# DLRM interaction tower: 17 of the 27 gram columns share slots of z, and layer 1 has 5 chunks of pairs in place of 7

## The chip, the cores and the metric

The kernel runs on one core of a Trainium2 chip. The time is the device time of one execution, in microseconds (us), from the first to the last instruction of that core with what lies around them. Three executions of the kernel before gave 159.77, 163.63 and 163.54 us; their median is 163.54 us.

## The reference

For each of 512 samples, 26 rows are looked up in 26 embedding tables (1000 to 125000 rows of 128 fp32 values), and with the sample's own vector `r_bottom_output` they make 27 features of 128 values. All dot products of two different features are taken (351 pairs); they and the bottom vector go through three dense layers:

```python
e = jnp.stack([tbl_0[ids[:, 0]], ..., tbl_25[ids[:, 25]]], axis=1)      # 512 x 26 x 128
all_emb = jnp.concatenate([r_bottom_output[:, None, :], e], axis=1)     # 512 x 27 x 128
gram = jnp.einsum('bfd,bgd->bfg', all_emb, all_emb)
z = gram[:, _TRIU_I, _TRIU_J]                                           # 351 pairs, i < j
h = jnp.concatenate([z, r_bottom_output], axis=1)                       # 512 x 479
h = jnp.maximum(h @ W_top1 + b_top1, 0.0)                               # 512 x 512
h = jnp.maximum(h @ W_top2 + b_top2, 0.0)                               # 512 x 256
y = h @ W_top3                                                          # 512 x 1
```

## The kernel before, in words

The 512 samples are four tiles of 128. The kernel's engines run in parallel, each through its own list of instructions; one list `WORK` (made by `order_of_work`, line 80) sets the order on the tensor, vector and scalar engines, and semaphores join them.

**Features.** Eight tables of 1000 rows (`ONE_HOT`) are looked up by matmuls: the table is split in a high and a low fp32r part (`table_hi` by the scalar engine, L550; `table_lo` by the vector engine, L482), one-hot matrices of 125x512 are made from the ids (L472 and L475 on the vector engine, L558 and L561 on the scalar engine), and the tensor engine multiplies them (L654, L658). The other 18 tables are gathered by 70 indirect DMAs that GpSimd issues (L378), and the tensor engine transposes them (L636). Each such product is a "fill" of one of four PSUM banks; it adds 1 to the semaphore `filled`, and the scalar or vector engine empties it into `feat` (L407). Both the next one-hot matrices (vector engine) and the emptying (scalar engine) wait for `filled`. Until the first gram the scalar engine empties every fill.

**Pairs.** For each tile there are two rounds of 16 samples in each of four 32-partition quadrants j (`CLASSES` = 4): `gram(t, r)` (L673) multiplies 64 samples' features by themselves into `gram_ps`. `empty_gram` (L421 to L436) then copies gram values into `z`, quadrant by quadrant: the source quadrant j (samples) and the destination quadrant c (the gram columns g with g mod 4 = c), 7, 7, 7 or 6 columns of 16 samples each. The vector engine does j = 0 and 1, the scalar engine j = 2 and 3, 8 copies each, side by side. `z` has 7 chunks of 128 rows: row 32c + f holds feature f against the chunk's column in that class, so each pair stands in it twice and the weight of one copy is zero. The scalar engine then rounds `z` to `z_hi` (L593), the vector engine makes `z_lo` (L512).

**Layers.** `layer1(t)` is 3 x 7 matmuls of 128x512 (L702, L703, L706: high x high, low x high, high x low; in tile 3 each is two of 256 columns), after `bottom_product(t)`, two matmul records of L679 that open the sum in `h1_ps`. `w1` is loaded in pieces of two chunks (four pieces, `W1_PIECES`) and split by the scalar engine (L566) and the vector engine (L488) between the last fills before gram 0 (`W1_AFTER`, L119). Layer 2 turns `h1` (L642, emptied at L415 and L418), then L717 to L732, and L540 ends a tile.

**Order around the change.** In tile 0 both gram halves stand together, then the transposes of the rest of tile 1, then `bottom[0]`, then `layer1[0]` (L95). In tiles 1 to 3 it is gram round 0, turn, bias, bottom product, gram round 1, layer 2 of the tile before (L97). At the start the tensor engine runs 24 transposes of the identity (`warm_up`, L736).

## Time and profile before

| | |
|---|---|
| runs of the kernel before | 159.77, 163.63, 163.54 us, median 163.54 us |
| the profiled execution's own time | 160.93 us |
| span from its first to its last instruction | 159.0 us |
| instructions | 3536 |
| mean granted clock of the tensor engine | 0.818 of full speed |
| busy: PE, PEld, DVE, ACT, POOL | 68%, 53%, 53%, 50%, 46% |
| moved by DMA | 14.85 MB |

PE is the tensor engine's matmuls, PEld its weight loads, DVE the vector engine, ACT the scalar engine, POOL GpSimd, SP the queue that issues the direct DMAs. "L673" is line 673 of the kernel. In a row of the timeline the columns are the start, the time it took (both us), the engine, the line, the operation with its tensors (out<-in) and shape, how many instructions the row holds, and in brackets how long the engine was idle before it and what ended that. "issue" is a time in which an engine waited for nothing that the profile shows; "remote" and "another core or an unknown queue" are waits that ended by an event whose source the profile could not name.

### The profile page before, as it was taken

Reading aid. Unit: us, or ns where it says so; the run is one execution under the profiler, and the core shown is the slowest. Engines: PE = TensorE matmul, PEld = TensorE weight load, DVE = VectorE, ACT = ScalarE, POOL = GpSimd, SP = SyncE. Lnnn points to the kernel's source line nnn. Section 1 sums busy time; section 2 is a strip of 40 time slices with the busy share of each in tenths; the row PEclk is TensorE's granted clock in tenths of the full one; section 3 lists DMA queues with packets and bytes.
Section 4 is the critical chain, followed back from the end, with each engine's and each line's share of the span. In section 5 each row is a group of like instructions: output and inputs, shape, how many; then the busy total and the mean of one; then the engine's idle time right before and its main releaser. Section 6 shows DMA issues by size and latency. Waiting matters only on the chain.

```text
span 159.0 us, 3536 instructions
## 1 busy us (share of the span) xinstructions
PE 108.6 (68%) x1453; PEld 85.0 (53%) x1453; DVE 84.2 (53%) x220; ACT 79.3 (50%) x155; POOL 72.5 (46%) x78
## 2 busy tenths in 40 slices
PE   6489705931000079995796358894999998978794
PEld 6476503710000047873585156683497877867793
DVE  2499119100000499949997029864567269166623
ACT  3099219000000499969999028741745197058220
POOL 4787778777772287756737714774000000000000
PEclk9959975595555556999699858998579999999999
DMA  4999999761221027481349210221000000000000
GB/s 59 296 272 259 260 250 248 144 179 54 60 52 33 2 54 189 164 317 41 101 144 282 54 37 16 53 47 36 4 4 0 4 6 0 4 4 4 0 0 1
DMA packets 6764, 14.85 MB, mean 93 GB/s; under 512 B 1943, under 2 KB 2584, under 8 KB 6749
## 3 DMA queue, kind: packets, MB, share of 16 engines
q1 hardware_dynamic: 4508, 10.04, 23.7%
q0 software_dynamic: 2240, 4.59, 11.3%
q8 instruction: 11, 0.18, 0.5%
q14 instruction: 5, 0.03, 0.1%
HBM read 14.62 MB, written 0.00 MB: 92 GB/s over the span
## 4 chain that ended last, share of the span: by engine, by line
ACT 29%; PE 25%; another core or an unknown queue 21%; issue 14%; DVE 9%; ACTq 0%; DVEq 0%
DVE z L435 8%; ACT distance L558 6%; PE gram_ps L673 6%; ACT feat L407 6%; ACT one_hot L561 6%; ACT table_hi L550 4%; PE h_ps L702 4%; PE h_ps L703 4%; PE h_ps L706 4%; ACT z_hi L593 2%; ACT w_hi L566 2%; PE h_ps L679 1%; ACT z L435 1%; PE fill_ps L642 1%
## 5 line engine op out<-in xcount | busy, mean ns | idle before, releaser
L378 POOL DMA_INDIRECT rows_sb<-tbl,ids_sb x70 | 71.6, 1023 | 36.3 <-issue 19.8
L472 DVE TENSOR_SCALAR_CACHE_REDUCE one_hot<-ids_spread_sb,row_number 125x512 fp32r<-125x512 int32 (+1 forms) x50 | 33.5, 720 | 39.0 <-remote 34.8
L654 PE MATMUL fill_ps<-one_hot,table_hi 125*128 125x512 f32 (+1 forms) x72 | 25.4, 491 | 21.6 <-DVE one_hot L472 14.8
L407 ACT COPY feat<-fill_ps 128x512 f32<-128x512 f32 (+2 forms) x24 | 19.1, 837 | 36.1 <-remote 36.0
L654 PEld LDWEIGHTS fill_ps<-one_hot,table_hi 125*128 125x128 f32 x72 | 15.3, 235 | 29.3 <-ACT feat L407 14.1
L435 DVE COPY z<-gram_ps 27x112 f32<-27x112 f32 x64 | 16.8, 262 | 13.5 <-PE gram_ps L673 12.8
L435 ACT COPY z<-gram_ps 27x112 f32<-27x112 f32 x64 | 15.5, 242 | 13.6 <-PE gram_ps L673 12.8
L658 PE MATMUL fill_ps<-one_hot,table_lo 125*128 125x512 f32 (+1 forms) x72 | 19.9, 421 | 1.8 <-issue 1.7
L673 PE MATMUL gram_ps<-feat 128*27 128x27 f32 x1024 | 14.0, 206 | 8.9 <-issue 7.2
L673 PEld LDWEIGHTS gram_ps<-feat 128*27 128x27 f32 x1024 | 11.9, 119 | 13.3 <-issue 12.1
L658 PEld LDWEIGHTS fill_ps<-one_hot,table_lo 125*128 125x128 f32 x72 | 15.2, 220 | 4.6 <-issue 1.2
L636 PE MATMUL fill_ps<-identity,rows_sb 128*128 128x128 f32 x70 | 11.1, 289 | 8.5 <-issue 8.3
L636 PEld LDWEIGHTS fill_ps<-identity,rows_sb 128*128 128x128 f32 x70 | 8.9, 149 | 11.2 <-issue 9.9
L702 PE MATMUL h_ps<-w_hi,z_hi 128*128 128x512 f32 (+1 forms) x28 | 10.4, 379 | 2.0 <-ACT z_hi L593 2.0
L561 ACT ACTIVATE one_hot<-distance,one 125x512 fp32r<-125x512 bf16 (+1 forms) x16 | 11.4, 710 | 0.5
L558 ACT ACTIVATE distance<-ids_spread_sb,minus_row 125x512 bf16<-125x512 int32 (+1 forms) x16 | 11.4, 714 | 0.2
L550 ACT CAST table_hi<-raw_sb 125x1024 fp32r<-125x1024 f32 x8 | 8.7, 1082 | 5.7 <-DMA raw_sb<-tbl 5.5
L703 PE MATMUL h_ps<-w_lo,z_hi 128*128 128x512 f32 (+1 forms) x28 | 9.9, 364 | 0.0
L482 DVE TENSOR_TENSOR table_lo<-raw_sb,table_hi 125x1024 fp32r<-125x1024 f32 x8 | 9.8, 1220 | 0.1
L600 ACT ACTIVATE h<-h_ps 64x512 f32<-64x512 f32 (+1 forms) x4 | 2.2, 540 | 13.9 <-PE h_ps L706 13.9
L702 PEld LDWEIGHTS h_ps<-w_hi,z_hi 128*128 128x128 f32 x28 | 5.3, 190 | 3.7 <-issue 2.2
L521 DVE TENSOR_SCALAR h<-h_ps 64x512 f32<-64x512 f32 (+1 forms) x4 | 2.5, 617 | 8.8 <-PE h_ps L706 8.8
(63 smaller groups left out, 119.4 us busy)
## 6 DMA issues: line engine op xcount, KB each, us to landing
raw_sb<-tbl SPq DMA_DIRECT2D x8, 448.0 KB
ids_spread_sb<-ids_by_table SPq DMA_DIRECT2D x9, 256.0 KB
rows_sb<-tbl,ids_sb POOLq DMA_INDIRECT x70, 2.7
raw_sb<-w SPq DMA_DIRECT2D x2, 512.0 KB
h<-w SPq DMA_DIRECT2D x1, 512.0 KB
w_sb<-w SPq DMA_DIRECT2D x1, 512.0 KB
h<-tbl SPq DMA_DIRECT2D x1, 448.0 KB
raw_sb<-tbl SPq DMA_DIRECT2D x8, 52.0 KB
```

The lines of the kernel that those rows point to most:

```text
L378: pool.indirect_dma_start(rows_sb[:, t % 2, i, :], None, tables[f], bass.IndirectOffsetOnAxis(ap=ids_sb[:, t, f:f + 1], axis=0),).then_inc ...
L407: copy_on(engine)(dst, src).then_inc(emptied[engine], 1)
L435: last = copy_on(engine)(dst, src.rearrange("f s g -> f g s"))
L472: nc.vector.tensor_scalar(chunk, ids_looked_up(n), this_row, 0.0, ALU.is_equal, ALU.add, accum_out=hits[0:SPREAD, n, c:c + 1]).then_inc(on ...
L558: nc.scalar.activation(like_ids(away, n), ids_looked_up(n), ACT.Abs, bias=minus_row[0:SPREAD, c:c + 1]).then_inc(distance_ready, 1)
L561: nc.scalar.activation(one_hot_chunk(n, c), away, ACT.Relu, bias=one[0:SPREAD], scale=-1.0).then_inc(one_hot_by_scalar_ready, 1)
L636: last = nc.tensor.transpose(bank[:, at * P:(at + 1) * P], rows_sb[:, t % 2, i], identity[:])
L654: nc.tensor.matmul(into, table_hi[0:SPREAD, m % 2, c], one_hot_chunk(m, c), start=(c == 0), stop=False)
L658: last = nc.tensor.matmul(into, table_lo[0:SPREAD, m % 2, c], one_hot_chunk(m, c), start=False, stop=(c == CHUNKS - 1))
L673: last = nc.tensor.matmul(gram_ps[CLASS * j:CLASS * j + FEATURES, s, 0:FEATURES], e, e, start=True, stop=True)
L702: nc.tensor.matmul(into, z_hi[:, t % 2, g], w1_hi[:, g, columns], start=False, stop=False)
L703: nc.tensor.matmul(into, z_hi[:, t % 2, g], w1_lo[:, g, columns], start=False, stop=False)
```

## The change

The gram matrix is symmetric, so 351 pairs need 351 rows of `z`, where 7 chunks hold 7 x 4 x 27. The first 17 columns (`FOLDED`) are folded: in the destination quadrants 0 and 1 the rows of column m that lie in a window of 8 after m are taken from column m, and the other rows from column m + 9, so two columns share a slot. The last ten columns go to quadrants 2 and 3 as before. This makes 5 chunks (`Z_CHUNKS`) in place of 7. The parts are:

- `empty_gram`: for each round the scalar engine makes 8 folded copies ("under", 64 elements for each partition: 4 columns of 16 samples) and 4 plain ones (80 elements); the vector engine makes 4 plain copies (80 elements) and 8 predicated copies ("over", `copy_predicated` under `fold_mask`, 80 or 64 elements) on top of the folded ones. Each of these 24 instructions raises a semaphore. The scalar engine waits ahead of its fifth folded copy for the vector engine's four plain ones, and ahead of each pair of plain copies for the predicated ones of that quadrant; the vector engine waits ahead of each pair of predicated copies for the scalar engine's two folded ones.
- `layer1`: 3 x 5 matmuls in place of 3 x 7 in each tile; `z`, `z_hi`, `z_lo` and the pairs' part of `w1` have 5 chunks in place of 7; `w1` has three pieces in place of four, and the split of one full piece falls away.
- the order in tile 0: `bottom[0]` stands between the two gram halves.
- the start: one iota on GpSimd and four small vector instructions make the mask; 43 matmuls of one column (`SHORT_WARM_UP`) stand ahead of the 24 transposes.

```diff
--- before.py
+++ after.py
@@ -58,7 +58,14 @@
 CLASSES = 4
 CLASS = P // CLASSES
 ROUNDS = 2
-Z_CHUNKS = -(-FEATURES // CLASSES)
+FOLDED = 17
+FOLD_SLOTS = 2
+WINDOW = FOLDED // 2
+PLAIN_SLOTS = CLASSES - FOLD_SLOTS
+Z_CHUNKS = -(-(WINDOW + 1) // FOLD_SLOTS)
+OVER = [range(q, WINDOW + 1, FOLD_SLOTS) for q in range(FOLD_SLOTS)]
+UNDER = ([range(q + WINDOW + 1, FOLDED, FOLD_SLOTS) for q in range(FOLD_SLOTS)] +
+         [range(FOLDED + q, FEATURES, PLAIN_SLOTS) for q in range(PLAIN_SLOTS)])
 
 W1_PIECE = 2
 W1_PIECES = -(-Z_CHUNKS // W1_PIECE)
@@ -70,6 +77,7 @@
 RAW_BUFFERS = 5
 IDS_BUFFERS = 4
 WARM_UP = 24
+SHORT_WARM_UP = 43
 
 
 def group(t, k):
@@ -92,7 +100,7 @@
         items += [look_up] + between[n:n + 1]
 
 
-    items += gram[0] + g[1][2:] + [bottom[0], layer1[0], late]
+    items += [gram[0][0], bottom[0], gram[0][1]] + g[1][2:] + [layer1[0], late]
     for t in range(1, TILES):
         items += [gram[t][0], turn[t - 1], bias[t - 1], bottom[t], gram[t][1], layer2[t - 1]]
         if t == 1:
@@ -109,6 +117,11 @@
             [("table", LATE)])
 
 
+def by_fold(i, m):
+
+    return m if m < i <= m + WINDOW else m + WINDOW + 1
+
+
 STAGES = ("layer1", "turn", "layer2", "bias", "bottom_product")
 WORK = order_of_work()
 LOADS = order_of_loads()
@@ -116,7 +129,7 @@
 TURNS = [w for w in WORK if w[0] == "turn"]
 BEFORE_GRAM = sum(w in FILLS for w in WORK[:WORK.index(("gram", 0, 0))])
 
-W1_AFTER = [FILLS.index(("one_hot", len(ONE_HOT) - n)) for n in (3, 2, 2, 1)]
+W1_AFTER = [FILLS.index(("one_hot", len(ONE_HOT) - n)) for n in (2, 2, 1)]
 
 
 def emptied_by(n):
...
@@ -367,6 +389,8 @@
             pool.affine_select(out=identity[:], in_=identity[:], compare_op=ALU.not_equal, fill=1.0, base=0,
                                pattern=[[-1, P]], channel_multiplier=1).then_inc(identity_ready, 1)
             pool.memset(one[:], 1.0).then_inc(one_ready, 1)
+            pool.iota(fold_step[:], pattern=[[-FOLD_SLOTS, Z_CHUNKS], [0, CLASS // ROUNDS]], base=0,
+                      channel_multiplier=1).then_inc(fold_step_ready, 1)
             pool.wait_ge(ids_loaded, 16)
             for t in range(TILES):
                 for k in range(len(GROUPS)):
@@ -424,16 +448,55 @@
             if t >= 1:
                 eng.wait_ge(z_hi_ready, ROUNDS * (t - 1) + r + 1)
                 eng.wait_ge(z_lo_ready, ROUNDS * (t - 1) + r + 1)
-            samples = slice(r * CLASS // ROUNDS, (r + 1) * CLASS // ROUNDS)
-            for j in range(CLASSES):
-                if j // 2 != engine:
-                    continue
-                for c in range(CLASSES):
-                    chunks = len(range(c, FEATURES, CLASSES))
-                    src = gram_ps[CLASS * j:CLASS * j + FEATURES, samples, c:FEATURES:CLASSES]
-                    dst = z[CLASS * c:CLASS * c + FEATURES, 0:chunks, j, r]
-                    last = copy_on(engine)(dst, src.rearrange("f s g -> f g s"))
-            last.then_inc(z_ready[engine], 1)
+            if engine == 1:
+                for j, c in folds():
+                    if (j, c) == (CLASSES // 2, 0) and PLAIN_SLOTS:
+                        eng.wait_ge(z_by_vector, (len(folds()) + len(plains())) * (ROUNDS * t + r) + len(plains()))
+                    under(nc.scalar, j, c, r).then_inc(z_by_scalar, 1)
+                for j, c in plains():
+                    if c == FOLD_SLOTS:
+                        eng.wait_ge(z_by_vector, (len(folds()) + len(plains())) * (ROUNDS * t + r) + len(plains()) +
+                                    FOLD_SLOTS * (j + 1))
+                    under(nc.scalar, j, c, r).then_inc(z_by_scalar, 1)
+                return
+            for j, c in plains():
+                under(nc.vector, CLASSES - 1 - j, c, r).then_inc(z_by_vector, 1)
+            for j, c in folds():
+                if c == 0:
+                    eng.wait_ge(z_by_scalar, (len(folds()) + len(plains())) * (ROUNDS * t + r) + FOLD_SLOTS * (j + 1))
+                over(j, c, r).then_inc(z_by_vector, 1)
+
+        def folds():
+
+            return [(j, c) for j in range(CLASSES) for c in range(FOLD_SLOTS)]
+
+        def plains():
+
+            return [(j, c) for j in range(CLASSES // 2) for c in range(FOLD_SLOTS, CLASSES)]
+
+        def under(engine, j, c, r):
+
+            copy = nc.scalar.copy if engine is nc.scalar else nc.vector.tensor_copy
+            src = gram_ps[CLASS * j:CLASS * j + FEATURES, in_round(r), UNDER[c].start:FEATURES:UNDER[c].step]
+            dst = z[CLASS * c:CLASS * c + FEATURES, 0:len(UNDER[c]), j, r]
+            return copy(dst, src.rearrange("f s g -> f g s")[:, 0:len(UNDER[c])])
+
+        def over(j, c, r):
+
+            count = len(OVER[c])
+            src = gram_ps[CLASS * j:CLASS * j + FEATURES, in_round(r), OVER[c].start:FEATURES:OVER[c].step]
+            dst = z[CLASS * c:CLASS * c + FEATURES, 0:count, j, r]
+            return nc.vector.copy_predicated(dst, fold_mask[CLASS * c:CLASS * c + FEATURES, 0:count],
+                                             src.rearrange("f s g -> f g s")[:, 0:count])
+
+        def in_round(r):
+
+            return slice(r * CLASS // ROUNDS, (r + 1) * CLASS // ROUNDS)
+
+        def wait_z_copied(eng, rounds):
+
+            for copied in (z_by_vector, z_by_scalar):
+                eng.wait_ge(copied, (len(folds()) + len(plains())) * rounds)
 
         def layer1_parts(t):
 
@@ -457,7 +520,21 @@
             nc.vector.memset(z[:], 1.0).then_inc(z_preset, 1)
             dve.wait_ge(iota_ready, 1)
             nc.vector.tensor_copy(row_number[:], row_number_i[:]).then_inc(row_number_ready, 1)
+            dve.wait_ge(fold_step_ready, 1)
+            for c in range(FOLD_SLOTS):
+                rows = slice(CLASS * c, CLASS * (c + 1))
+                middle = (CLASS + 1) * c + (WINDOW + 1) / 2
+                nc.vector.tensor_scalar(fold_away[rows], fold_step[rows], -middle, None,
+                                        ALU.add).then_inc(fold_away_ready, 1)
+            folded = slice(0, CLASS * FOLD_SLOTS)
+            dve.wait_ge(fold_away_ready, FOLD_SLOTS)
+            nc.vector.tensor_tensor(fold_square[folded], fold_away[folded], fold_away[folded],
+                                    ALU.mult).then_inc(fold_square_ready, 1)
+            dve.wait_ge(fold_square_ready, 1)
+            nc.vector.tensor_scalar(fold_mask[folded], fold_square[folded], WINDOW * WINDOW / 4, None,
+                                    ALU.is_lt).then_inc(fold_mask_ready, 1)
             dve.wait_ge(row_number_ready, 1)
+            dve.wait_ge(fold_mask_ready, 1)
 
             def make_one_hot(n):
 
@@ -586,8 +663,7 @@
                     if t == 0 and r == 0:
                         act.wait_ge(z_preset, 1)
                     empty_gram(act, 1, t, r)
-                    act.wait_ge(z_ready[0], ROUNDS * t + r + 1)
-                    act.wait_ge(z_ready[1], ROUNDS * t + r + 1)
+                    wait_z_copied(act, ROUNDS * t + r + 1)
                     if t >= 2:
                         act.wait_ge(layer1_done, t - 1)
                     nc.scalar.copy(round_of(z_hi[:, t % 2], r), z[:, :, :, r]).then_inc(z_hi_ready, 1)
@@ -664,9 +740,7 @@
                 if r == 0:
                     all_emptied(needed_by(t))
                 if t >= 1:
-                    for engine in (0, 1):
-
-                        pe.wait_ge(z_ready[engine], ROUNDS * (t - 1) + r + 1)
+                    wait_z_copied(pe, ROUNDS * (t - 1) + r + 1)
                 for s in range(r * CLASS // ROUNDS, (r + 1) * CLASS // ROUNDS):
                     for j in range(CLASSES):
                         e = feat[:, TILES * (CLASS * j + s) + t, :]
@@ -690,8 +764,7 @@
             def layer1(t):
 
                 if t == LAST:
-                    for engine in (0, 1):
-                        pe.wait_ge(z_ready[engine], ROUNDS * (t + 1))
+                    wait_z_copied(pe, ROUNDS * (t + 1))
                     bottom_product_part(t, *layer1_parts(t)[1])
                 if t == 0:
                     pe.wait_ge(w1_lo_ready, W1_PIECES)
@@ -737,6 +810,8 @@
 
 
                 pe.wait_ge(identity_ready, 1)
+                for _ in range(SHORT_WARM_UP):
+                    nc.tensor.matmul(h1_ps[0:CLASS, 0:1], identity[:, 0:CLASS], identity[:, 0:1], start=True, stop=True)
                 for _ in range(WARM_UP):
                     nc.tensor.transpose(h1_ps[:, 0:P], identity[:], identity[:])
 
@@ -777,10 +852,22 @@
     pair = np.zeros((FEATURES, FEATURES), np.int64)
     pair[np.triu_indices(FEATURES, k=1)] = np.arange(FEATURES * (FEATURES - 1) // 2)
     pairs = np.zeros((P, Z_CHUNKS + 1, HIDDEN1), w1.dtype)
-    for j in range(FEATURES):
-        for i in range(j):
-            lo, hi = sorted((POSITIONS[i], POSITIONS[j]))
-            pairs[CLASS * (j % CLASSES) + i, j // CLASSES] = w1[pair[lo, hi]]
+    placed = set()
+
+    def place(i, j, q, g):
+        lo, hi = sorted((POSITIONS[i], POSITIONS[j]))
+        if i != j and (lo, hi) not in placed:
+            placed.add((lo, hi))
+            pairs[CLASS * q + i, g] = w1[pair[lo, hi]]
+
+    for i in range(FEATURES):
+        for q in range(CLASSES):
+            for g in range(Z_CHUNKS):
+                if q >= FOLD_SLOTS and g < len(UNDER[q]):
+                    place(i, UNDER[q][g], q, g)
+                elif q < FOLD_SLOTS and i < FOLDED and g < len(OVER[q]) and by_fold(i, OVER[q][g]) < FOLDED:
+                    place(i, by_fold(i, OVER[q][g]), q, g)
+    assert len(placed) == FEATURES * (FEATURES - 1) // 2
     pairs[FEATURES, 0] = np.asarray(inputs["b_top1"])
     pairs[:, Z_CHUNKS] = w1[w1.shape[0] - D:]
 
```

## Rows read from the trace of the kernel before

**Rows 1.** The page: busy time of each engine, and the last chain by engine

```profile
PE 108.6 (68%) x1453; PEld 85.0 (53%) x1453; DVE 84.2 (53%) x220; ACT 79.3 (50%) x155; POOL 72.5 (46%) x78
...
ACT 29%; PE 25%; another core or an unknown queue 21%; issue 14%; DVE 9%; ACTq 0%; DVEq 0%
```

**Rows 2.** Waits: who waited for whom, us in total, times, longest us

```profile
ACT feat L407 <- remote: 36.0, 4, 26.1
DVE one_hot L472 <- remote: 34.8, 3, 25.7
...
PEld gram_ps L673 <- issue: 12.1, 16, 1.5
```

**Rows 3.** Timeline of PE, 12 to 60 us

```profile
18.41 0.60 PE L636 MATMUL fill_ps<-identity,rows_sb 128*128 128x128 f32 x4
25.19 2.04 PE L654 MATMUL fill_ps<-one_hot,table_hi 125*128 125x512 f32 x4 [6.18 <-issue]
...
56.15 2.05 PE L654 MATMUL fill_ps<-one_hot,table_hi 125*128 125x512 f32 x4 [11.58 <-DVE one_hot L472]
```

**Rows 4.** Timeline of ACT, the same stretch

```profile
23.07 1.17 ACT L407 COPY feat<-fill_ps 128x512 f32<-128x512 f32 x1 [6.13 <-remote]
...
54.02 1.17 ACT L407 COPY feat<-fill_ps 128x512 f32<-128x512 f32 x1 [26.05 <-remote]
```

**Rows 5.** Timeline of PE, the first gram round

```profile
86.60 0.56 PE L673 MATMUL gram_ps<-feat 128*27 128x27 f32 x44 [0.91 <-ACT feat L407]
...
93.42 2.48 PE L673 MATMUL gram_ps<-feat 128*27 128x27 f32 x190 [1.10 <-issue]
```

**Rows 6.** Timeline of all engines, tile 0, 94 to 101 us

```profile
94.51 4.41 DVE L435 COPY z<-gram_ps 27x112 f32<-27x112 f32 x16 [6.89 <-PE gram_ps L673]
...
96.73 0.57 ACT L593 CAST z_hi<-z 128x448 fp32r<-128x448 f32 x1 [0.22 <-DVE z L435]
...
97.43 1.17 PE L679 MATMUL h_ps<-w_bottom,feat 128*128 128x512 f32 x2
...
100.14 0.47 PE L702 MATMUL h_ps<-w_hi,z_hi 128*128 128x512 f32 x1 [1.53 <-ACT z_hi L593]
```

**Rows 7.** Timeline of DVE, tiles 1 and 2

```profile
117.12 2.19 DVE L435 COPY z<-gram_ps 27x112 f32<-27x112 f32 x8 [1.30 <-PE gram_ps L673]
...
127.11 2.19 DVE L435 COPY z<-gram_ps 27x112 f32<-27x112 f32 x8 [0.53 <-PE gram_ps L673]
...
131.22 2.18 DVE L435 COPY z<-gram_ps 27x112 f32<-27x112 f32 x8
```

**Rows 8.** Groups by line and shape: count | busy us, mean ns of one | idle before

```profile
L435 DVE COPY z<-gram_ps 27x112 f32<-27x112 f32 x48 | 12.7, 265 | 13.3 <-PE gram_ps L673 12.8
...
L435 DVE COPY z<-gram_ps 27x96 f32<-27x96 f32 x16 | 4.0, 252 | 0.2
...
L435 ACT COPY z<-gram_ps 27x112 f32<-27x112 f32 x48 | 11.8, 246 | 13.4 <-PE gram_ps L673 12.8
...
L418 DVE TENSOR_TENSOR one_hot<-fill_ps,one_hot 128x256 fp32r<-128x256 f32 x2 | 0.8, 425 | 0.6 <-ACT one_hot L415 0.6
```

**Rows 9.** Timeline of PE, layer 1 of tile 1

```profile
124.11 1.75 PE L706 MATMUL h_ps<-w_hi,z_lo 128*128 128x512 f32 x7
```

**Rows 10.** Chain of waits (start us, us, what), layer 1 of tile 3

```profile
153.28 0.84 PE gram_ps L706 x7
```

**Rows 11.** Timeline of ACT and DVE, split of w1

```profile
83.77 1.06 ACT L566 CAST w_hi<-raw_sb 128x1024 fp32r<-128x1024 f32 x1
...
85.06 1.22 DVE L488 TENSOR_TENSOR w_lo<-raw_sb,w_hi 128x1024 fp32r<-128x1024 f32 x1
```

**Rows 12.** Timeline of PE and DVE, the start

```profile
1.45 4.38 PE L741 MATMUL h_ps<-identity 128*128 128x128 f32 x24 [1.45 <-POOL identity L367]
8.47 1.08 PE L630 MATMUL fill_ps<-identity,bottom_sb 128*128 128x128 f32 x4 [2.63 <-issue]
...
6.05 0.74 DVE L472 TENSOR_SCALAR_CACHE_REDUCE one_hot<-ids_spread_sb,row_number 125x512 fp32r<-125x512 int32 x1 [4.22 <-DMA ids_spread_sb<-ids_by_table]
```

11 lines of the change are left out of this document (10 added, 1 removed).

## The prediction

> **What bounds the kernel now.** No engine does: I read the page first, and its busiest engine, PE, works 108.6 of 159.0 us, while the last chain passes through ACT, PE, DVE, an unnamed source (21%) and bare issue (14%) [rows 1]. So the time is a string of hand-overs, and each edit has to be priced at the place where the string passes.
>
> The waits come next. Two of them are far larger than any work in this change: ACT and DVE stand still for up to 26.1 and 25.7 us on an event that the profile cannot name [rows 2]. The timeline shows where. PE starts the last look-up matmuls and four transposes by 18.41 us [rows 3], yet ACT, which waits for just such a fill, goes on at 23.07, and again only at 54.02, after 26.05 us [rows 4]; PE itself resumes at 25.19 and 56.15 [rows 3]. Both are waits for PE's semaphore `filled`. PE's own records lie long before, so PE's reports arrive late, or its records tell of starts whose ends came late. Why, this trace does not show. About 31 us of the kernel hang on that.
>
> A smaller case of the same sort stands at the first gram: round 0 begins at 86.60 and its first 44 records take 0.56 us, but the burst that ends it starts at 93.42 [rows 5]. PE's weight loads were idle 12.1 us "on issue" ahead of gram instructions in all [rows 2]. About 6 us of it are here.
>
> From 94 us on the string is clean, and this is where the change works: gram round, 8 copies on DVE beside 8 on ACT, `z_hi` on ACT, layer 1 on PE. DVE takes 2.19 us for its 8 copies (2.18 to 2.19 in all late rounds) [rows 7], and PE starts layer 1 only when `z_hi` is there (1.53 us idle at 100.14) [rows 6].
>
> **The change part by part.** The trace of before has its own execution at 160.93 us; the sum is made against that.
>
> Emptying a gram round. DVE's copies last 265 ns for 112 elements and 252 for 96 [rows 8], so 0.81 ns an element; 8 of them take 2.19 us [rows 7], about 10 ns more than their durations each. 80 elements then take 249 ns from start to start, 64 take 236. The changed DVE has 4 plain copies of 80, 4 predicated of 80 and 4 of 64: with a predicated copy at a copy's price, 4 x 249 + 4 x 249 + 4 x 236 = 2.94 us, 0.75 more than now. The predicated copy is not in the trace. Below, I let the round cost 0.5 more (a masked copy somewhat cheaper than a copy, which no row excludes). Above, the two-input operation L418 takes 425 ns for 256 elements [rows 8], 218 beyond its elements against 174 for a copy, 44 ns more; with that and a second pass over the elements (about 58 ns) each of 8 costs 0.10 more, 1.6 us a round. I take 0.75: source in PSUM, one output and size are those of the copies. ACT makes 12 copies where it made 8, at 246 ns or less [rows 8], at most 2.95 us; it is about even with DVE. The waits across: ACT's fifth copy waits for DVE's four plain copies, 1.0 us in, when ACT has done about as much; DVE's first predicated pair waits for ACT's first two copies, long done. Behind these waits stand only the same round's copies, and behind those `z_hi` and PE. I put them at nothing while the two engines start together; where DVE starts late, as in round 1 of tiles 2 and 3 (it has L418 to do first), ACT waits for it, but DVE's chain sets the end there anyhow.
>
> How many rounds count: both of tile 0 (DVE's 16 copies run on without a break, 4.41 us [rows 6]), round 1 of tile 1 (117.12), both of tile 2 (127.11 and 131.22) [rows 7] and both of tile 3, the same pattern. Round 0 of tile 1 is covered by PE's bottom product and gram. Seven rounds x 0.75 = +5.25 us (bounds +3.5 and +11.2).
>
> The Trainium skill, "VectorE: DVE Perf Modes", section "The TRN2 errata — SBUF-src ops pay a fixed extra latency per instruction", speaks against the change: many small tiles pay the fixed cost once each, and it gives VectorE 120 cycles plus one for each element from PSUM. By that estimate a round would go from about 1.9 to 2.5 us, +0.5, and the sum would be 1.5 us lower; the measured copies have the larger fixed part, and they stand in the sum.
>
> `z_hi` is 320 elements for 448 (0.57 us now [rows 6]): 128 x 0.81 ns = 0.10 less, seven times, -0.7 us. `z_lo` shrinks too, beside PE's first ten layer-1 matmuls: nothing.
>
> Layer 1. Seven matmuls of 512 columns take 1.75 us [rows 9], 0.25 each; six go in each of tiles 0 to 2, 3 x 1.5 = -4.5 us. In tile 3 seven of 256 columns take 0.84 [rows 10], twelve go: -1.44. All of it lies on the string, since DVE, ACT and the next gram wait behind it.
>
> Split of w1. One full piece goes: 1.06 us on ACT and 1.22 on DVE [rows 11]. ACT leads to the emptying that the first gram waits for (0.91 us [rows 5]): -1.06 us. On SP's queue one load of w1 falls away, and the late table's load waits for table 6 in place of 7; both only come earlier.
>
> Bottom product of tile 0. Its two records take 1.17 us at 97.43 [rows 6]. Between the halves they put gram round 1 off by that, from about 95.9 to 97.1, while DVE and ACT are at round 0 until 96.7 now and 97.5 then. Zero; if round 0 ended earlier than I think, at most 1.2. Its weights come earlier than now by the load that fell away.
>
> Start. A gram matmul shows as two records, so 43 short matmuls are 86. The nearest rows differ much: 190 gram records in 2.48 us [rows 5], 13 ns each over four quadrants, or 1.1 us in all; 24 transposes in 4.38 us [rows 12], 183 ns each, or 15.7 us. I take the gram's price four times over, as these use one quadrant: 4.5 us. PE is idle 2.63 us ahead of the bottom transposes [rows 12]; the rest, 1.9 us, moves PE's look-ups from 18.4 to 20.3, before the 23.07 at which anything moves. Zero by that cover; without it up to 13. "TensorE: Matmul & The Clock Gate", section "Wait — 56ns, not 53.3ns?", in the Trainium skill has a floor of about 25 ns from matmul to matmul, an estimate of 2.2 us in all, which would fit the gap whole. The mask's iota and four small vector instructions lie in DVE's 4.22 us of idle time ahead of its first one-hot [rows 12]: nothing.
>
> Sum: +5.25 - 0.7 - 5.94 - 1.06 = -2.45 us, 160.93 to 158.5. The bounds of the copies make it -4.2 to +3.5. The other runs shown are 159.77, 163.54 and 163.63, so the execution lies 1.6% under the median; on the median the sum gives 161.1. I take the middle, 159.8.
>
> **The rivals.**
> *A: PE's hold-ups shrink, faster by far.* They depend on something that the change shifts: 86 records before everything, 60 weight loads and matmuls fewer in layer 1, a pause between the first grams, 0.5 MB less of w1 ahead of them. For it: the holes are 6 us at the first gram [rows 5] and 31 us before [rows 4], and nothing computed explains them. Against: ACT's release at 54.02 stands far behind PE's records, and nothing before it is taken away. If the gram's hole goes, 153; if the long one shortens by ten too, 143 to 150.
> *B: they grow, slower.* The 86 records and their length fall at the start, just before the stretch of late reports. If they run at the transposes' price PE is 13 us late, and its second look-up ends at 31 in place of 18.4; ACT's 23.07 becomes 27 or later, and the wait to 54.02 may move along. +4 to +13 on the sum: 164 to 173. It decides from the point where the short matmuls take over 8 us (18.4 + 8 - 2.6 passes 23.07). A lesser slower mechanism of the same price: the masked copy at its upper end, 1.6 a round, +6 on the sum, 165.
> *C: a swap and no more.* The copies give back all of layer 1's gain and the split of w1 was covered: +5.25 - 0.7 - 5.94 + 0 and a wait of 0.1 to 0.2 us in each round make about 0, 161 to 163.
> *D: the change does not do what it says*: PE could find something else late after the shorter layer 1. In tile 2 DVE is the one that gram and layer wait for, so this I hold for small; it is in C.
>
> **How the numbers follow.** Forecast 0.50 (157 to 163), A 0.20, B 0.17 (with the dear masked copy), C 0.13. Against the median of 163.54, 2% is 3.3 us, about what a measurement of this kernel can tell from no change; the runs alone spread by 3.9 us. Of the forecast I count 0.22 as faster and 0.28 as within 2%, A is faster, of B 0.14 slower and 0.03 within, of C 0.12 within and 0.01 slower. That is faster 0.42, same 0.43, slower 0.15. The range goes from 150 to 167: it leaves out the deep end of A (0.07) and the far end of B (0.10).
>
> **What the changed profile would show.** Right: late rounds with 12 operations on DVE in 2.9 to 3.0 us, ACT's just inside them; 15 records of layer 1 in 3.5 us (30 of 256 columns in tile 3); `z_hi` at 0.47; three pieces of w1; the first gram about a microsecond earlier; ACT's release still near 54. Wrong: predicated copies over 0.30 us each; ACT idle inside a round on DVE; PE's first look-up after 11 us; above all, a release of ACT that is no longer near 23 and 54 us, or a first gram that runs through.

## The result, and the profile after

The kernel after took 169.77 us (median of 10 runs, 167.1 to 172.28); beside it the kernel before took 162.4 us (10 runs, 159.68 to 165.0). The ratio is 1.052, with an interval of 1.044 to 1.060: slower. The medians are over all runs; a kernel's times fall into a faster and a slower group some per cent apart, and the ratios compare the faster ones only. The forecast of 159.8 us and its range up to 167 missed; what came has the sign of rival B.

The profiled execution took 168.47 us, its span is 166.6 us, 7.6 more than before. The page's row of busy times, and the clock that PE was granted in 40 slices (tenths of full speed):

```profile
PE 111.9 (67%) x1509; PEld 83.0 (50%) x1509; DVE 88.7 (53%) x255; ACT 81.7 (49%) x186; POOL 70.6 (42%) x79
...
PEclk9999999999999999999999858997559999999689
```

PE is busy 3.3 us more than before [rows 1], DVE 4.5 and ACT 2.4. The clock is full until 90 us, so a low clock does not explain a later start. The waits (us in total, times, longest):

```profile
DVE one_hot L549 <- PE fill_ps L734: 39.5, 1, 39.5
ACT feat L431 <- remote: 37.8, 1, 37.8
POOL rows_sb L402 <- PE fill_ps L712: 21.1, 3, 12.3
```

One wait of 37.8 us stands on ACT where four made 36.0 before [rows 2]. The timeline of PE from its start:

```profile
1.45 4.70 PE L814 MATMUL h_ps<-identity 128*32 128x1 f32 x85 [1.45 <-POOL identity L389]
6.42 0.19 PE L814 MATMUL h_ps<-identity 128*32 128x1 f32 x1 [0.28 <-issue]
6.55 1.79 PE L816 MATMUL h_ps<-identity 128*128 128x128 f32 x7
8.70 0.46 PE L816 MATMUL h_ps<-identity 128*128 128x128 f32 x1 [0.37 <-issue]
...
23.04 0.47 PE L816 MATMUL h_ps<-identity 128*128 128x128 f32 x1 [0.34 <-issue]
25.17 0.37 PE L706 MATMUL fill_ps<-identity,bottom_sb 128*128 128x128 f32 x1 [1.65 <-issue]
...
29.38 0.37 PE L706 MATMUL fill_ps<-identity,bottom_sb 128*128 128x128 f32 x1 [1.02 <-issue]
30.82 0.59 PE L730 MATMUL fill_ps<-one_hot,table_hi 125*128 125x512 f32 x1 [1.06 <-issue]
...
49.77 0.58 PE L734 MATMUL fill_ps<-one_hot,table_lo 125*128 125x512 f32 x1 [2.21 <-issue]
...
52.57 3.27 PE L734 MATMUL fill_ps<-one_hot,table_lo 125*128 125x512 f32 x6 [0.81 <-issue]
```

and of ACT:

```profile
54.14 1.18 ACT L431 COPY feat<-fill_ps 128x512 f32<-128x512 f32 x1 [37.80 <-remote]
55.87 1.21 ACT L431 COPY feat<-fill_ps 128x512 f32<-128x512 f32 x1 [0.56 <-PE fill_ps L734]
```

The 43 short matmuls, 86 records, take the 5 us that they were given. Behind them PE does not run on: from 8.70 to 52.57 its matmuls and weight loads start one by one, mostly 0.70 or 1.40 us apart, with "issue" ahead of each, whatever their shape. The 24 transposes, 4.38 us before [rows 12], last until 23.5, and the first look-up starts at 30.82. In the kernel before, it started at 9.20, and the second was recorded by 18.57:

```profile
9.20 3.13 PE L654 MATMUL fill_ps<-one_hot,table_hi 125*128 125x512 f32 x8
12.18 2.00 PE L658 MATMUL fill_ps<-one_hot,table_lo 125*128 125x512 f32 x8
...
16.46 2.11 PE L658 MATMUL fill_ps<-one_hot,table_lo 125*128 125x512 f32 x8
```

PE is held there too, and this shows first in its reports, the steps of the semaphore `filled`: the last record of the first look-up ends at 14.18 and ACT goes on at 23.07; that of the second ends at 18.57 and ACT goes on at 54.02 [rows 4]. PE waits in turn for one-hot matrices that wait for these reports, and from about 34 us on its own records stand singly as well. In the kernel after, the transposes of `bottom_sb` are recorded by 29.75 and reported at 54.14, the first look-up is reported at 55.87. So the stretch ends at the same time in both kernels, and by then PE has two look-ups less, and ACT two emptied fills. The first gram:

```profile
91.54 0.56 PE L747 MATMUL gram_ps<-feat 128*27 128x27 f32 x45 [0.92 <-ACT feat L431]
...
97.65 0.99 PE L747 MATMUL gram_ps<-feat 128*27 128x27 f32 x62 [1.13 <-issue]
98.57 2.12 PE L753 MATMUL h_ps<-w_bottom,feat 128*128 128x512 f32 x2
```

It starts 4.9 us later than before [rows 5]; its hold-up, about 6 us, is as it was. The moved bottom product takes 2.12 us where it took 1.17 [rows 6]; the clock granted from 98.57 to 100.62 us, behind the hold-up, was 0.50. In tile 2, DVE:

```profile
132.32 1.06 DVE L482 COPY z<-gram_ps 27x80 f32<-27x80 f32 x4 [0.53 <-PE gram_ps L747]
133.42 2.09 DVE L489 COPY_PREDICATED z<-fold_mask,gram_ps 27x80 f32<-27x80 int32 x8
136.72 0.69 DVE L442 TENSOR_TENSOR one_hot<-fill_ps,one_hot 128x512 fp32r<-128x512 f32 x1 [1.20 <-ACT one_hot L439]
137.44 1.06 DVE L482 COPY z<-gram_ps 27x80 f32<-27x80 f32 x4
138.53 2.08 DVE L489 COPY_PREDICATED z<-fold_mask,gram_ps 27x80 f32<-27x80 int32 x8
```

and ACT:

```profile
133.42 1.85 ACT L482 COPY z<-gram_ps 27x64 f32<-27x64 f32 x8 [0.22 <-DVE z L482]
135.55 0.46 ACT L669 CAST z_hi<-z 128x320 fp32r<-128x320 f32 x1 [0.28 <-DVE z L489]
```

A round runs 3.18 us on DVE, 2.19 before [rows 7]. At the end PE waits for it, and its layer 1 starts at half clock (0.50 from 155.9 to 159.1 us), records 0.21 us apart instead of 0.12:

```profile
155.92 1.27 PE L753 MATMUL gram_ps<-w_bottom,feat 128*128 128x256 f32 x2 [2.29 <-DVE z L489]
156.63 0.77 PE L775 MATMUL h_ps<-w_hi,z_hi 128*128 128x256 f32 x1
157.21 0.41 PE L776 MATMUL h_ps<-w_lo,z_hi 128*128 128x256 f32 x1
```

The stages by the start of ACT's first gram copy of each tile, in us; the right half is for two experiments below, without indirect gathers:

| | before | after | | before_direct | after_direct | |
|---|---|---|---|---|---|---|
| start to tile 0 | 94.49 | 98.73 | +4.24 | 55.10 | 53.70 | -1.40 |
| tile 0 to 1 | 17.14 | 18.60 | +1.46 | 15.26 | 15.83 | +0.57 |
| 1 to 2 | 15.48 | 14.99 | -0.49 | 14.65 | 15.28 | +0.63 |
| 2 to 3 | 14.73 | 15.27 | +0.54 | 14.74 | 15.22 | +0.48 |
| 3 to the end | 17.2 | 19.0 | +1.8 | 17.9 | 19.4 | +1.5 |

### The profile page after: what moved, and what is told of

Same layout as the page of the kernel before. It is cut to its first block, busy times and chain, and to the rows that moved or that the text cites. A ratio compares the mean times of both kernels' runs of the same rounds, so it can differ in the third digit from the quotient of the medians.

```text
span 166.6 us, 3714 instructions
## 1 busy us (share of the span) xinstructions
PE 111.9 (67%) x1509; PEld 83.0 (50%) x1509; DVE 88.7 (53%) x255; ACT 81.7 (49%) x186; POOL 70.6 (42%) x79
## 4 chain that ended last, share of the span: by engine, by line
PE 36%; issue 30%; ACT 21%; DVE 11%; POOL 0%; DVEq 0%; POOLq 0%; ACTq 0%
DVE z L489 7%; PE gram_ps L747 6%; ACT feat L431 6%; PE h_ps L816 5%; ACT distance L635 4%; DVE z L482 3%; ACT table_hi L627 3%; PE fill_ps L730 3%; PE fill_ps L734 3%; PE h_ps L775 3%; PE h_ps L814 3%; ACT one_hot L638 3%; PE h_ps L776 3%; PE h_ps L779 2%; ACT z_hi L669 2%
## 5 line engine op out<-in xcount | busy, mean ns | idle before, releaser
L402 POOL DMA_INDIRECT rows_sb<-tbl,ids_sb x70 | 69.5, 994 | 43.8 <-PE fill_ps L712 21.1
L431 ACT COPY feat<-fill_ps 128x512 f32<-128x512 f32 (+2 forms) x24 | 19.1, 841 | 39.3 <-remote 37.8
L730 PE MATMUL fill_ps<-one_hot,table_hi 125*128 125x512 f32 (+1 forms) x72 | 23.8, 435 | 15.9 <-issue 15.1
L482 ACT COPY z<-gram_ps 27x64 f32<-27x64 f32 (+1 forms) x96 | 19.9, 207 | 20.1 <-PE gram_ps L747 14.8
L730 PEld LDWEIGHTS fill_ps<-one_hot,table_hi 125*128 125x128 f32 x72 | 13.6, 207 | 23.0 <-issue 20.2
L489 DVE COPY_PREDICATED z<-fold_mask,gram_ps 27x80 f32<-27x80 int32 x64 | 14.9, 233 | 2.0
L482 DVE COPY z<-gram_ps 27x80 f32<-27x80 f32 x32 | 7.8, 243 | 13.5 <-PE gram_ps L747 12.7
L816 PE MATMUL h_ps<-identity 128*128 128x128 f32 x24 | 8.4, 416 | 8.6 <-issue 8.6
L775 PE MATMUL h_ps<-w_hi,z_hi 128*128 128x512 f32 (+1 forms) x20 | 8.6, 430 | 4.1 <-ACT z_hi L669 4.1
L816 PEld LDWEIGHTS h_ps<-identity 128*128 128x128 f32 x24 | 4.1, 198 | 12.6 <-issue 12.4
L776 PE MATMUL h_ps<-w_lo,z_hi 128*128 128x512 f32 (+1 forms) x20 | 7.9, 396 | 0.0
```

What stands on the lines that cost most here:

```text
L402: pool.indirect_dma_start(rows_sb[:, t % 2, i, :], None, tables[f], bass.IndirectOffsetOnAxis(ap=ids_sb[:, t, f:f + 1], axis=0),).then_inc ...
L431: copy_on(engine)(dst, src).then_inc(emptied[engine], 1)
L482: return copy(dst, src.rearrange("f s g -> f g s")[:, 0:len(UNDER[c])])
L489: return nc.vector.copy_predicated(dst, fold_mask[CLASS * c:CLASS * c + FEATURES, 0:count], src.rearrange("f s g -> f g s")[:, 0:count])
L730: nc.tensor.matmul(into, table_hi[0:SPREAD, m % 2, c], one_hot_chunk(m, c), start=(c == 0), stop=False)
L816: nc.tensor.transpose(h1_ps[:, 0:P], identity[:], identity[:])
```

## The experiments

Each group ran on one chip beside the kernel before. "Released" is the end of ACT's last long wait for a fill, "first gram" PE's first record of it. The edits are shown shortened: semaphore steps and waits that go with them are left out, and `...` marks what is cut within a line.

### The parts of the start (kernel before 160.11 us)

`before_short` is the kernel before with the short matmuls alone, `after_no_short` the kernel after without them (the base of several more), `after_no_warm_up` drops the 24 transposes as well, `after_late_gathers` holds GpSimd's gathers of tile 1.

```diff
# before_short            # after_no_short: = 0
+SHORT_WARM_UP = 43
# after_no_warm_up, on after_no_short
-WARM_UP = 24
+WARM_UP = 0
# after_late_gathers, on after_no_short
+if t == 1 and k == 0:
+    pool.wait_ge(filled, looked_up(0))
```

> The kernel before, with nothing but the 43 short matmuls added. Theory 1: PE's records are held up from about 8 us on, the first gram starts near 91 us, and the time is 165 to 169 us. Rival: 160 to 164 us as before.

Measured 165.38 us (162.0 to 166.62), 5.3 above the kernel before (158.39 to 162.26) by the medians. Released at 53.77, first gram at 90.66.

> The kernel after, without the 43 short matmuls at the start. Two losses are to be told apart: the first gram starts 4.9 us later than before (91.5 against 86.6), and from there to the end it takes 75.1 us against 72.4. Theory 1, the short matmuls make the first part late: the first gram starts at 85 to 87 us and the time is 162 to 165 us. Rival, they don't matter and the lateness before gram 0 is from something else in the change: first gram still near 91, time 168 to 171 us.

Measured 163.35 us, ratio 1.023 (1.012 to 1.034). First gram at 87.12, released at 58.83. The kernel after stands 6.4 us above this one by the medians, on two chips. The short matmuls are most of the loss, and the rest loses too.

> The kernel after, without the short matmuls and without the 24 transposes. If PE's hold-up depends on how many instructions PE has put through by then (theory 1a), the reports come earlier and the time falls below that of the kernel with the transposes, to 155 to 160 us. If the hold-up ends near 54 us whatever PE has done (theory 1b), ACT is released near 54 again and the time is within 2 us of the kernel without the short matmuls, 162 to 165.

Measured 161.9 us, ratio 1.016 (1.005 to 1.026). Neither expectation fits. By PE's records four look-ups were through at 30.6 us, but the third was reported only at 39.23 and the fourth at 65.20; PE's records stand singly from 46 to 65 us. The stretch only moved. The first gram came at 85.03.

> The kernel after, without the short matmuls, and GpSimd issues the gathers of tile 1 only after the first look-up is reported. If GpSimd's stream of gathers is what holds PE's reports (theory G), that stream pauses at about 25 us, PE's reports come then, ACT goes on at 25 to 30 in place of 54, and the time falls by 10 us or more, to 145 to 155. If it is the 10 MB of direct loads or what is left behind of them (theory D), ACT is released near 54 all the same, GpSimd's gathers of tile 1 move behind that and the time is 163 or more, up to 175.

Measured 163.48 us, ratio 1.020. The report came at 18.57 us, before GpSimd was through with tile 0, so nothing was held: it tells nothing of its question.

### The start, the gathers, the loads or the copies (kernel before 159.25 us)

```diff
# before_no_warm_up
-WARM_UP = 24
+WARM_UP = 0
# gathers_wait, on after_no_short
+if t == 1 and k == 0:
+    pool.wait_ge(filled, looked_up(1))
# extra_loads, on after_no_short: three unread loads of 0.5 MB behind the first tables
+for i in range(3):
+    sp.dma_start(unused[:, i], ...)
# two_masked, on after_no_short: 6 of a round's 8 predicated copies left out
+if j > 0: continue
```

> The kernel before, without its 24 transposes at the start. In the kernel after without short matmuls, taking the transposes out brought the time from 163.35 to 161.9 us. If PE's early instructions are a burden on their own (theory 1a), the kernel before gains as much: 157 to 159.5 us where it stands at 160.1. If they only warmed the clock, it loses: 160.5 to 163.

Measured 162.08 us (160.16 to 163.04), about 2.8 above the kernel before: an earlier start of PE's look-ups alone gains nothing.

> The kernel after without short matmuls; GpSimd issues the gathers of tile 1 only when the second look-up is reported (the run before, with the first look-up, let them go on without a pause, since that report came at 18.6 us). Theory G, the stream of gathers holds PE: GpSimd falls silent at about 25 us and the second look-up is reported by 25 to 32 us, ACT never stands still for more than 12 us, time below 158. Theory D, the direct loads (10 MB in the first 30 us) hold PE: the report comes at 40 us or later with GpSimd silent, and the time is 165 to 180 us, since the gathers then come late.

Measured 163.08 us. GpSimd was silent from 25.8 to 28.73. The second look-up was reported at 28.49, which tells little, since it was at 27.94 in `after_no_short` too. But the third, reported at 58.83 there, was reported by 33.32 here, and PE ran freely up to 46.8, though the gathers had gone on. Then it was slow until 77.1, five us past the last of them (71.70). The stretch hangs on the gathers and is put off by a pause, but is not shortened. The time fits neither expectation.

> The kernel after without short matmuls, with three more direct loads of 0.5 MB each, that nobody reads, behind the first five tables on SP's queue. Theory D: the stretch in which PE stands still gets longer, ACT's late release moves from 58.8 to 63 us or later, and the time rises by 4 us or more, to 167 or more. Theory G: the gathers are unchanged, the late release stays within 2 us of 58.8, and the time stays within 162 to 165.5 us.

Measured 163.2 us, released at 53.58, where the theory of the loads had it at 63 or later: 1.5 MB more of direct loads make nothing worse. That theory falls. (The release itself moves from one execution to the next: 58.83 in `after_no_short`, 51.50 in `no_short_again`, the same kernel.)

> The kernel after without short matmuls, with 2 of the 8 predicated copies of each round (the other 6, quadrants 1 to 3, are left out, so most folded pairs keep the wrong half). Theory 2, the seven rounds of emptying on the string are what turned layer 1's gain into a loss: the round falls from 3.2 to about 2.9 us on ACT, which then has 12 copies and sets the end, so that a round gives back only 0.3 to 0.5 us, and the time falls by 2 to 4 us, to 159.5 to 161.5. Rival, DVE's rounds are hidden and something else in the change costs the tail: within 1 us of 163.35.

Measured 162.48 us, ratio 1.020 by the medians, against 1.023 for its base: under the gain that was expected, and inside the rival's window. From the first copy of a round to `z_hi` it is 3.02 us instead of 3.22, since ACT's 12 copies and its wait for DVE's plain ones end then. Both engines are at 3 us for a round; relief on one gives 0.2.

### Without indirect gathers (kernel before 163.14 us, 157.13 to 164.24)

`before_plain_gpsimd`, `before_direct` and `after_direct` load rows of one table without an index, so the look-up of the gathered rows is left out.

```diff
# before_plain_gpsimd
-pool.indirect_dma_start(rows_sb[:, t % 2, i, :], None, tables[f], ...)
+pool.dma_start(rows_sb[:, t % 2, i, :], tables[ONE_HOT[0]][0:P])
# before_direct, after_direct: the same load issued by SP
+sp.dma_start(rows_sb[:, t % 2, i, :], tables[ONE_HOT[0]][0:P])
# after_old_order, on after_no_short
-items += [gram[0][0], bottom[0], gram[0][1]] + g[1][2:] + [layer1[0], late]
+items += gram[0] + g[1][2:] + [bottom[0], layer1[0], late]
```

> The kernel before, with GpSimd's 70 indirect gathers replaced by as many plain loads of the same size (128 rows of 256 or 512 bytes from one table, no index), still issued by GpSimd behind the same waits. It leaves out the look-up of the gathered rows. Theory G1 (it is the indexing, the indirect form of the transfer, that slows PE to one instruction per 0.70 or 1.40 us): the stretch from 18 to 54 us goes, ACT is released near 25 instead of 54 and the time falls by 20 to 30 us, to 130 to 140. Theory G2 (it is that GpSimd makes the descriptors of any transfer it issues, and the slowness is of that): the stretch stays as long as GpSimd's issues run, and if these last as long as now (1.0 us each) the time is 157 to 162. Rival P (the slowness is PE's own, from what it was fed, and only by chance beside the gathers): 158 to 163 and ACT released at 54 in spite of shorter issues.

Measured 123.61 us (120.04 to 124.55), under the 130 to 140 expected. GpSimd still issues all 70, the first 17 of them in one row, 0.54 us each.

> The kernel before, with the 70 gathers replaced by as many plain loads of the same size issued by SP between its other loads; GpSimd issues none. It leaves out the look-up of the gathered rows. Theory G (PE is slowed by GpSimd's transfers alone): PE never starts one instruction per 0.70 or 1.40 us, ACT's releases have no gap over 10 us, the first gram runs through in about 3 us, and the time is 120 to 140 us, then bounded by the loads (15 MB) and the string of hand-overs. Rival P (the slowness is PE's own or comes with any transfers): the gap of 20 us or more stays, 155 to 165.

Measured 118.11 us (117.52 to 119.45). PE's work in 20 to 52 us, in the view by stretches (busy us and count of PE, PEld, DVE, ACT, POOL; clock, share and GB/s of the DMA):

```profile
20.00:52.00 32.00, 27.61 (x115) 19.36 (x116) 30.29 (x71) 31.48 (x42) 0.00 (x0) 1.00 0.88 234
```

ACT works 31.5 of 32 us. The same view of the kernel before and of the kernel after, in that order:

```profile
20.00:56.00 36.00, 8.87 (x20) 5.34 (x20) 7.20 (x18) 6.78 (x9) 23.67 (x25) 0.57 0.47 112
```

```profile
20.00:56.00 36.00, 12.32 (x25) 6.79 (x26) 0.13 (x1) 1.30 (x2) 21.69 (x23) 1.00 0.44 99
```

PE puts through 20 and 25 matmuls in 36 us, at a granted clock of 0.57 and of 1.00: the clock is not what limits it. In the kernel before, part of this is PE's wait for one-hot matrices, which wait for its own late reports. The indirect gathers cost this kernel some 40 us.

> The kernel after, whole (43 short matmuls, shared slots, moved bottom product), with the same 70 plain loads on SP's queue. It leaves out the look-up of the gathered rows. If the change loses only because PE's start runs into the slow stretch (4.9 us of the 7.6) and by its dearer emptying, this one stands 0 to 3 us above before_direct, with the start of the first gram within 1 us of it. If the short matmuls cost their length whatever the gathers do, its first gram starts 2 to 5 us later than in before_direct and it stands 5 to 8 us above.

Measured 120.89 us (120.55 to 121.5), 2.8 above `before_direct`. Its first gram copy comes 1.40 us earlier, with the short matmuls in place: without indirect gathers no price of theirs is seen. From there on the rows of the table above show what the slots do, and from tile 0 to 1 the moved product with them.

> The kernel after without its short matmuls, and with the bottom product of tile 0 back behind gram round 1, so that only the shared slots are left of the change. after_no_short gave 163.0 to 163.5 beside a kernel before of 159.3 to 160.1, a ratio of 1.02. If the moved bottom product costs nothing, as predicted, the ratio is again 1.015 to 1.025 and the loss of 3 us is all in the emptying of the gram rounds. If it costs its length (1.2 us), or holds up the first gram, the ratio falls to 1.005 to 1.013.

Measured 161.53 us, 1.6 under the median of a kernel before that spread over 7 us, but 2% above its two fastest runs (157.13 and 159.03). The spread left the moved bottom product in question.

### The moved product (kernel before 159.4 us)

```diff
# no_short_again = after_no_short, old_order_again = after_old_order
# before_new_order: the kernel before
-items += gram[0] + g[1][2:] + [bottom[0], layer1[0], late]
+items += [gram[0][0], bottom[0], gram[0][1]] + g[1][2:] + [layer1[0], late]
```

> The kernel after without its short matmuls, as in after_no_short, now on one chip with the next two. If the moved bottom product costs about 2 us (theory M), it stands 1.5 to 2.5 us above old_order_again. If the product costs nothing (theory N) and the earlier difference was that of two chips, both are within 0.8 us of each other.

Measured 163.76 us, ratio 1.041 (1.030 to 1.053).

> The kernel after without its short matmuls and with the old order: the shared slots alone. Counted between the two kernels with plain loads, from tile to tile, the slots cost +0.5 us in each of three tiles, +2.0 in the last rounds of tile 3 and -0.5 behind them, less 1.4 up to the first gram: +1.8. So theory N: 1.01 to 1.02 of the kernel before; theory M: 0.985 to 1.005.

Measured 160.94 us, ratio 1.022 (1.014 to 1.031): the shared slots alone lose 2%, as theory N had it or a little more, and over theory M's window. But it stands 2.8 us under `no_short_again`, which is theory M's side.

> The kernel before, with the bottom product of tile 0 between the halves of gram 0 and nothing else changed. Theory N (as predicted: PE's 1.2 us lie beside the emptying of round 0): within 0.8 us of the kernel before. Theory M (it puts off gram round 1, its transposes or layer 1, or it comes in the slow stretch): 1.5 to 2.5 us above it.

Measured 162.69 us, ratio 1.030 (1.011 to 1.048), 3.3 above by the medians: the move alone loses between 1 and 5%, so the product is not free. One place shows its price. GpSimd's last gather, of `no_short_again` and then of `old_order_again`:

```profile
109.28 0.95 POOL L402 DMA_INDIRECT rows_sb<-tbl,ids_sb  x1 [0.30 <-issue]
```

```profile
107.42 1.33 POOL L402 DMA_INDIRECT rows_sb<-tbl,ids_sb  x1 [0.30 <-issue]
```

The gathers of tile 3 wait for the transposes of tile 1's rows, and the moved product stands ahead of those, 2.1 us long. PE's gram of tile 1 is held until 2 us after the last gather: it bursts at 111.11 and at 109.43. From ACT's first gram copy of tile 0 to that of tile 1 it is 16.76 and 16.88 us with the slots and the old order (`after_old_order`, `old_order_again`), 18.49 and 18.96 with the slots and the move (`no_short_again`, `after_no_short`); 17.14 in the kernel before, 18.96 in `before_new_order`. So the move costs 1.8 to 1.9 us there.

A second place costs as much, but is not the move's. PE in tile 3 of `before_new_order`:

```profile
140.41 1.12 PE L673 MATMUL gram_ps<-feat 128*27 128x27 f32 x110 [0.83 <-DVE feat L407]
143.72 0.34 PE L673 MATMUL gram_ps<-feat 128*27 128x27 f32 x18 [2.18 <-issue]
```

A gram round stops for 2.2 us in its middle, and this is nearly all that the profiled execution loses behind tile 1. One packet of 16 KB on the queue of instructions runs just then, from 141.11 for 1.36 us. In the kernel before, where this round runs through at 140.5, the packets come at 135.98 and 142.60. All eight runs with indirect gathers, the slots and the transposes, but without the short matmuls, stop at the same record of PE (number 2496) for 2.0 to 2.6 us; the kernel after, with 86 matmul and 86 weight load records more ahead, does not. Among them are both with the old order. `loads_between` below, with the list of PE's instructions of the kernel before, stops at the very place of `before_new_order`, and `memset_between`, with the same list, does not. `loads_between`:

```profile
151.27 1.12 PE L680 MATMUL gram_ps<-feat 128*27 128x27 f32 x110 [0.83 <-DVE feat L414]
154.41 0.42 PE L680 MATMUL gram_ps<-feat 128*27 128x27 f32 x18 [2.02 <-issue]
```

So this stop comes or stays away without any change to PE's list, and what decides it is not shown. The Trainium skill, "Runtime: NRT & Kernel Launch", section "Instruction fetch mechanics", says that instructions are refilled in blocks of 16 KB and that the cost is "mostly hidden"; the packets agree in size, and here one of them goes with a stop of 2.2 us in the open.

### Which gathers (kernels before 159.4 and 161.81 us)

`half_indirect` replaces every second gather by a plain load (the look-up of these rows is left out); the other two leave nothing out.

```diff
# half_indirect
+if i % 2:
+    pool.dma_start(rows_sb[:, t % 2, i, :], tables[ONE_HOT[0]][0:P])
+    continue
# loads_between: behind each of the 36 gathers of tiles 0 and 1
+pool.dma_start(unread[:, column:column + 2], tables[ONE_HOT[0]][0:P, 0:2])
# memset_between: at the same place, unread of 576 elements
+pool.memset(unread[:], 0.0).then_inc(paused, 1)
+pool.wait_ge(paused, t * len(GATHERED) + i + 1)
```

> The kernel before, with every second of GpSimd's indirect gathers replaced by a plain load of the same size issued by GpSimd: 35 to 40 gathers in place of 70. It leaves out the look-up of the replaced rows. If PE's slow stretch lasts as long as indirect gathers are in work, in proportion to their number: GpSimd is through with tiles 0 and 1 at about 35 to 38 us instead of 49 (1.0 us for a gather, 0.5 for a load), ACT's last release comes at 36 to 43 and the time is 138 to 148. If alternation gives PE time to recover: no gap over 5 us, 120 to 130. If a few gathers start it and it lasts by itself: release still near 54, 155 to 163.

Measured 123.59 us (122.91 to 126.05): the long stretch is gone, not halved; a hold-up of 6 us in the first gram (56 to 62 us) is left.

> The kernel before, all gathers in place, with an unread load of 8 bytes for each of 128 partitions issued by GpSimd behind each of the 36 gathers of tiles 0 and 1. If pace or alternation cures PE's slow stretch: the gathers of tiles 0 and 1 end near 70 (36 x 1.87), those of tile 3 near 110 to 115, ACT has no gap over 10 us in the look-ups, and the time is 132 to 148, under both kernels. If the number of gathers, or of descriptors made, is what counts: PE is slow until about 72 to 76 and the time is 175 to 190.

Measured 173.0 us, ratio 1.077 (1.070 to 1.085): under the 175 that goes with the number of gathers, and far over the 132 to 148 of the pace.

> The kernel before, all gathers in place, with a memset of 576 elements for each partition (0.6 us, an estimate of one element per ns from the 205 ns of the memset of 128) behind each of the 36 gathers of tiles 0 and 1. Pace theory: as loads_between, 132 to 148. Alternation theory (another transfer has to lie between two gathers): the slow stretch lasts until about 72 to 76, and the time is 175 to 190.

Measured 172.55 us, ratio 1.075 (1.063 to 1.086). The times miss what was expected of them, and yet the traces settle pace against alternation. The view by stretches, `memset_between`:

```profile
20.00:56.00 36.00, 26.43 (x122) 19.26 (x125) 31.80 (x73) 32.39 (x43) 31.00 (x37) 0.97 0.73 200
```

With a gather every 1.82 us and no transfer between, PE puts through 122 matmuls in the look-ups, where 20 went through before, and ACT's first gram copy starts at 60.94 instead of 94.49 (DVE's at 94.51 [rows 6]). From 72.8 us the 34 gathers of tiles 2 and 3, without a memset, go every 1.25 us, and eleven us later it is:

```profile
85.00:120.00 35.00, 5.12 (x33) 2.97 (x32) 0.57 (x3) 0.74 (x1) 23.64 (x25) 0.54 0.18 47
```

PE is slow from 84 to 121 us, in the gram of tile 1, until after the last gather (115.01). `loads_between`, with 1.87 us between gathers, does the same. So what makes the long stretch is an unbroken row of indirect gathers 1.25 us apart, and neither the number of gathers nor what lies between them.

The slower pace lightens the hold and does not lift it. The two gram rounds of tile 0 take 9 us in `memset_between` (55.91 to 64.85) and go in bursts, one for each gather; PE and GpSimd:

```profile
57.09 0.90 PE L678 MATMUL gram_ps<-feat 128*27 128x27 f32 x55 [0.41 <-issue]
58.24 0.32 PE L678 MATMUL gram_ps<-feat 128*27 128x27 f32 x4 [0.25 <-issue]
58.98 0.79 PE L678 MATMUL gram_ps<-feat 128*27 128x27 f32 x45 [0.43 <-issue]
...
57.63 0.95 POOL L380 DMA_INDIRECT rows_sb<-tbl,ids_sb  x1 [0.27 <-POOL unread L385]
...
59.45 0.95 POOL L380 DMA_INDIRECT rows_sb<-tbl,ids_sb  x1 [0.27 <-POOL unread L385]
```

The bursts start 0.3 to 0.4 us after a gather's record ends and stop as long after the next one starts. All 70 gathers at the slower pace would end near 130 us, which with the last tile's 17 us gives about 150, under both kernels; that is an estimate and was not run.

## Why the prediction was wrong

- **The start, "Zero by that cover; without it up to 13".** This step failed. The length of the short matmuls was right (86 records in 5.0 us, 4.5 predicted), and PE would have been 2 us late. But the 23.07 us at which ACT went on [rows 4] was no cover: PE had its two look-ups recorded just before it slowed down, and a start 5 us longer puts the 24 transposes and both look-ups into the slow stretch. The price is what PE no longer does before 54 us: +4.2 us at the first gram, +5.3 us on the whole with the short matmuls alone. Rival B named the place and the kind of price, but its point of decision (over 8 us) and its cause (the transposes' price for each short matmul) were wrong: at 5 us it was decided. That PE's reports come late was read rightly (8.9 and 35.5 us behind the records in the kernel before), but they were taken for something beside PE's work, which would leave that work unharmed. PE's own records slow down with them, and its rows with "issue" ahead of single matmuls, from 34 us on in the kernel before, were there to be read.
- **The moved bottom product, "Zero".** It failed too. Beside the emptying of round 0 it was covered, as worked out; the queue that was overlooked is POOL's, whose gathers for tile 3 wait for transposes now behind the product, and PE's gram waits out those gathers. It took 2.12 us, not 1.17, over the "at most 1.2" that was allowed for. From tile 0 to 1 it costs 1.8 to 1.9 us; the 3.3 us by which `before_new_order` stands higher hold the stop of 2.2 us as well, which the old order has in other kernels.
- **Emptying, "+0.75" a round.** The sign and the mechanism were right, the term was too small: 3.18 us on DVE where 2.94 was forecast, and 3.23 from first copy to `z_hi` where it was 2.22, so +1.0. The predicated copy was priced well: 241 ns for 80 elements, where a plain one takes 243, and 224 for 64. What was wrong is that smaller copies follow each other sooner: all 12 stand 0.27 us apart from start to start, where the 8 of before, of 112 and 96 elements, stood 0.28 apart. (The lower estimate that stands beside it, +0.5, was further off; by its own terms it goes to 2.4 us, not to 2.5.) In the second round of a tile ACT starts ahead of DVE and waits 1.15 us for it; this costs nothing, as forecast, for DVE's 12 run on without a break, 137.44 to 140.61.
- **Layer 1, -5.94, and `z_hi`, -0.7.** Nearly right: from the first record of layer 1 to the next gram it is 3.61 us (127.39 to 131.00) where it was 4.97 (120.82 to 125.79), so 1.36 a tile and not 1.5; `z_hi` takes 0.10 less. In tiles 0 to 2 two rounds at about +1 each, less this, leave the +0.5 to +0.6 a tile of the right half of the table. In tile 3 the saving of 1.44 does not cover +2.0 of the rounds and the half clock at the start of layer 1: +1.5 to +1.8.
- **Split of w1, -1.06.** It fits where the string passes there: -1.40 up to the first gram in `after_direct`, though no run has this part alone. In the kernel after it is lost behind the later look-ups.
- **The sum.** Forecast -2.45. Without indirect gathers the change costs +1.8 in the spans and +2.8 in the medians, and about +0.5 in each tile where only the slots differ, so the slots lose by themselves. With the gathers, alone: slots +2% (1.5 us by the medians, 3.6 by the ratio), product +3.3, short matmuls +5.3. They do not add up to the 7.4 of the whole: each moves the same holes, and the profiled runs of the first two have the stop at record 2496, which neither the kernel before nor the kernel after has.
- **Rival A** (the holes shrink) rested on nothing that proved true of this change; the holes have their cause in GpSimd. That they are worth 40 us is more than any rival gave.

## What to carry to other kernels

Where an engine's single instructions stand with "issue" ahead of them, at even distances whatever their shape, or its semaphore steps come long after its records, look for another engine that holds it: here the end of the stretch belonged to GpSimd's gathers, and work put ahead of it was not covered by it but pushed into it. Ask of a moved step also whose buffers it frees later, down to GpSimd's queue. Copies that replace matmuls have to be counted from start to start and on both engines: 80 elements in place of 112 brought them no closer together (0.27 us, 0.28 before), and relief on one engine gives no more than the other's slack (0.2 us here). And compare more than one profiled execution before a hole is put down to an edit: the stop of 2 us was there with and without it.
